# A woven MoE, attention, MoE kernel: one more half step between the second statistics and xn2, and the fifth batch's tile check split around the first tile

### What does this kernel compute?

```python
def _layernorm(x): return (x - mean(x)) / sqrt(var(x) + eps)

def ffn(x):                      # 8 experts, 2 for each row, F = 512
    scores = x @ gate_w.T
    mult1, mult2, idx = _sparse_mixer_top2(scores, 0.01)
    for e in range(8):
        w_tok = mult1 * (idx[:, 0] == e) + mult2 * (idx[:, 1] == e)
        out += w_tok[:, None] * ((silu(x @ w1[e].T) * (x @ w3[e].T)) @ w2[e].T)

def attn(x):                     # 4 heads of 32, linear attention with relu
    q, k, v = relu(q), relu(k), [v, 1]
    vk = einsum('bhdn,bhne->bhde', v, k)
    out = einsum('bhde,bhen->bhdn', vk, q)
    return (out[:-1] / (out[-1:] + 1e-15)) @ W_proj.T + b_proj

x = x + 0.5 * ffn(layernorm(x))          # layer 0 of the names below
x = x + attn(layernorm(x))
x = x + 0.5 * ffn(layernorm(x))          # layer 1 of the names below
```

### What was edited?

Every stage behind the statistics of `x2` (from `xn2_rows` on) gets a number greater by one on every engine; `y_sum`, `x_and_experts`, `x2_stats`, `batch_rstd2` and `x_and_bias` keep theirs. In layer 0's check of five batches, the first half (`early_ranks`, `early_places`) goes from u = 6 to u = 5, ahead of the first tile's gate and up products; the second half (`early_lists`, `early_tables`) stays behind them. Six idle products (`keep_busy(6)`) behind it go.

```diff
@@ gpsimd @@
             weave(step, rest,
-                  (scatter_group(3), 20), (scatter_group(2), 19), (scatter_group(1), 18), (scatter_group(0), 17),
-                  (batch_rstd, 9), (x_and_bias, 2), (batch_rstd2, 1))
+                  (scatter_group(3), 21), (scatter_group(2), 20), (scatter_group(1), 19), (scatter_group(0), 18),
+                  (batch_rstd, 10), (x_and_bias, 2), (batch_rstd2, 1))
@@ scalar @@
-                rest += [(lambda e=e: write_pad(0, e), 19 + e), (lambda e=e: write_pad(1, e), START[NB - 1] + 17 + e)]
+                rest += [(lambda e=e: write_pad(0, e), 19 + e), (lambda e=e: write_pad(1, e), START[NB - 1] + 18 + e)]
             weave(step, rest,
-                  (routing_tanh, 14), (scores_copy, 12), (xnT_copy, 11), (attT_copy, 7), (kv_copy, 4),
-                  (q_copy, 4), (xn2T_copy, 3))
+                  (routing_tanh, 15), (scores_copy, 13), (xnT_copy, 12), (attT_copy, 8), (kv_copy, 5),
+                  (q_copy, 5), (xn2T_copy, 4))
@@ vector @@
-            rest = ((lambda: early_places(0, 5), 6), (lambda: early_tables(0, 5), 6), (lambda: route_top(last_b, 0), 7),
+            rest = ((lambda: early_places(0, 5), 5), (lambda: early_tables(0, 5), 6), (lambda: route_top(last_b, 0), 7),
...
             weave(step, rest,
-                  (last(late_tables, 1), 18), (last(late_places, 1), 17),
-                  (check(early_tables, 1), 18), (check(early_places, 1), 17),
-                  (place_sums, 16), (slot_rows, 16), (known, 16), (place_rows, 15),
-                  (route_choose, 14), (route_count, 14), (route_top, 13),
-                  (xn_rows, 10), (x3_stats, 9), (x3, 8), (att_den, 6), (att_div, 6), (kv_mask, 5),
-                  (xn2_rows, 2), (x2_stats, 1), (y_sum, 0), (x_and_experts, 0))
+                  (last(late_tables, 1), 19), (last(late_places, 1), 18),
+                  (check(early_tables, 1), 19), (check(early_places, 1), 18),
+                  (place_sums, 17), (slot_rows, 17), (known, 17), (place_rows, 16),
+                  (route_choose, 15), (route_count, 15), (route_top, 14),
+                  (xn_rows, 11), (x3_stats, 10), (x3, 9), (att_den, 7), (att_div, 7), (kv_mask, 6),
+                  (xn2_rows, 3), (x2_stats, 1), (y_sum, 0), (x_and_experts, 0))
@@ tensor @@
-            weave(step, ((lambda: early_ranks(0, 5), 6), (lambda: early_lists(0, 5), 6), (lambda: keep_busy(6), 6), (lambda: ranks(last_b, 0), 12),
+            weave(step, ((lambda: early_ranks(0, 5), 5), (lambda: early_lists(0, 5), 6), (lambda: ranks(last_b, 0), 12),
...
-                  (last(late_lists, 1), 18), (check(early_lists, 1), 18),
-                  (last(late_ranks, 1), 17), (check(early_ranks, 1), 17), (group_rows, 16), (ranks, 15),
-                  (scores, 12), (xn_transposes, 11), (project, 8),
-                  (att_transposes, 7), (attend, 6), (kv_sum, 5), (kv_in, 4), (q_in, 4), (xn2_transposes, 3))
+                  (last(late_lists, 1), 19), (check(early_lists, 1), 19),
+                  (last(late_ranks, 1), 18), (check(early_ranks, 1), 18), (group_rows, 17), (ranks, 16),
+                  (scores, 13), (xn_transposes, 12), (project, 9),
+                  (att_transposes, 8), (attend, 7), (kv_sum, 6), (kv_in, 5), (q_in, 5), (xn2_transposes, 4))
```

More of the change, by code:

```diff
@@ L100 @@
 assert all(b2 - b1 >= 3 for b1, b2 in zip(START, START[1:]))
-assert all(START[m - 1] + 18 < 2 * (STEP0[1] + c - 2)
+assert all(START[m - 1] + 19 < 2 * (STEP0[1] + c - 2)
            for m, c in zip([m for m, _ in CHECKS[1]] + [NB], (0,) + tuple(c for _, c in CHECKS[1])))
```

### Where does the old version spend its time?

How to read it: one execution, slowest core, us unless ns; L and a number is a source line. 1 busy time by engine, 2 the same in 40 slices (tenths; PEclk the granted TensorE clock), 3 DMA queues, 4 the chain that set the end, 5 groups by cost and what they waited for, 6 DMA issues and landing times.

```text
span 309.3 us, 7759 instructions
## 1 busy us (share of the span) xinstructions
PE 269.6 (87%) x2293; PEld 257.6 (83%) x2293; DVE 163.8 (53%) x742; ACT 123.5 (40%) x325; POOL 160.0 (52%) x198
## 2 busy tenths in 40 slices
PE   0746899999999999999778898989999999999930
PEld 0535799999999999999777797979999999999920
DVE  7876366412221374888968677685663222221442
ACT  3733234344444445353332434334343444444410
POOL 5576554777333353454676746566477333333330
PEclk9999999999999999999999999999999999999995
DMA  5995795896776887434333666544568577767653
GB/s 140 371 420 226 259 269 199 273 326 220 279 249 241 278 277 255 164 128 143 100 110 109 209 226 229 184 171 158 202 224 276 181 254 258 255 248 248 204 166 100
DMA packets 43449, 68.28 MB, mean 221 GB/s; under 512 B 5616, under 2 KB 29552, under 8 KB 43280
## 3 DMA queue, kind: packets, MB, share of 16 engines
q1 hardware_dynamic: 36016, 57.19, 53.7%
q0 software_dynamic: 4416, 9.12, 8.9%
q10 hardware_dynamic: 2976, 1.46, 1.7%
HBM read 16.79 MB, written 12.15 MB: 94 GB/s over the span
## 4 chain that ended last, share of the span: by engine, by line
PE 73%; DVE 14%; issue 5%; DMA 3%; ACT 2%; ACTq 1%; POOL 0%; SPq 0%; DVEq 0%; POOLq 0%
PE bank L1323 38%; PE bank L1336 18%; PE bank L1208 3%; PE bank L1195 2%; PE bank L1305 2%; PE bank L1389 2%; DVE hT L987 1%; DVE stats L768 1%; PE bank L1404 1%; DMA results<-y,xg 1%; PE bank L1397 1%; ACT xnT L618 1%; DMA Y<-results 1%; DVE half_exp L863 1%; DMA X<-x_in 1%
## 5 line engine op out<-in xcount | busy, mean ns | idle before, releaser
L1323 PE MATMUL bank<-xT,w 128*128 128x128 f32 x1184 | 148.1, 278 | 1.9 <-ACT xT L618 1.4
L1323 PEld LDWEIGHTS bank<-xT,w 128*128 128x128 f32 x1184 | 140.2, 194 | 4.1 <-ACT xT L618 2.8
L530 POOL DMA_INDIRECT results<-y,xg x74 | 72.2, 975 | 72.3 <-ACT y L681 63.1
L987 DVE TENSOR_TENSOR hT<-bank,silu 128x512 f32<-128x512 f32 x74 | 50.9, 688 | 87.2 <-PE bank L1323 80.6
L1336 PE MATMUL bank<-w_sb,hT 128*128 x592 | 78.6, 276 | 0.7 <-ACT y L681 0.7
L523 POOL DMA_INDIRECT sorted_rows<-xrow,slot x64 | 61.9, 967 | 27.6 <-issue 17.3
L1336 PEld LDWEIGHTS bank<-w_sb,hT 128*128 128x128 f32 x592 | 72.1, 192 | 1.5 <-issue 1.1
L618 ACT ACTIVATE silu<-bank 128x512 f32<-128x512 f32 x74 | 44.2, 597 | 40.1 <-PE bank L1323 37.8
L681 ACT ACTIVATE y<-bank,xg 128x128 f32<-128x128 f32 x74 | 27.2, 367 | 39.2 <-PE bank L1336 36.7
L618 ACT ACTIVATE xT<-bank 128x128 f32<-128x128 f32 x74 | 20.6, 278 | 42.2 <-PE bank L1305 37.5
L516 POOL TENSOR_TENSOR rstd<-var_eps,minus_half 128x2 f32<-128x2 f32 (+1 forms) x22 | 16.4, 746 | 36.1 <-DVE var_eps L778 36.1
(11 more groups left out here) (138 smaller groups left out, 248.0 us busy)
## 6 DMA issues: line engine op xcount, KB each, us to landing
w<-w_all SPq DMA_DIRECT2D x74, 512.0 KB, 3.1
xg<-sorted_rows SPq DMA_DIRECT2D x74, 65.0 KB, 2.6
w_all<-w_in SPq DMA_DIRECT2D x2, 2048.0 KB, 14.3
Y<-results SPq DMA_DIRECT2D x15, 256.0 KB, 3.7
w_sb<-w_in SPq DMA_DIRECT2D x1, 2048.0 KB, 21.6
results<-y,xg POOLq DMA_INDIRECT x74, 2.5
sorted_rows<-pad_rows ACTq DMA_DIRECT2D x16, 65.0 KB
X<-x_in SPq DMA_DIRECT2D x8, 128.0 KB, 3.1
```

Of the source, the lines that this page charges most:

```text
L530: g.indirect_dma_start(out=results[f], out_offset=bass.IndirectOffsetOnAxis(ap=xg[f][:, s, C:C + 1].bitcast(I32), axis=0), in_=y[f][:, s, ...
L987: v.tensor_tensor(hT[:, pair(f, c), :], up_ps[:], silu[:, pair(f, c), :], ALU.mult).then_inc(hT_ready[f], 1)
L1323: last = mm(ps[:, cols], w13[f][:, c % WR, i, cols], rows, start=True, stop=True)
```

### How fast was the old version?

| | before |
|---|---|
| time, median of 3 (lowest to highest) | 311.73 us (311.62 to 312.21) |
| the profiled execution's own time | 311.08 us |
| its span | 309.3 us |
| mean granted TensorE clock | 0.986 |
| TensorE matmuls (PE), weight loads (PEld) busy | 269.6 us (87%), 257.6 us (83%) |
| VectorE (DVE), ScalarE (ACT), GpSimd (POOL) busy | 163.8, 123.5, 160.0 us |
| chain that ended last, by engine | PE 73%, DVE 14%, issue 5%, DMA 3%, ACT 2% |
| a tile's load of rows (`xg<-sorted_rows`), issue to landing | 2.6 us, median of 74 |

### Faster or slower?

Slower: a run takes 4.3% more time than it did.

The changed kernel took 325.67 us (median of four, 322.83 to 326.85), the one before 311.97 us beside it. The ratio is 1.0431, 95% interval 1.0396 to 1.0466: 13.4 us slower. The profiled execution took 322.83 us, with a span of 321.1 us, so its trace shows 11.8 us of the loss; it is the fastest of the four, and their mean granted clocks are 0.957 to 0.967 against 0.986 before.

A forecast was written before the change was run, and what follows sets the result against it. The prediction took TensorE, with short waits, to bound the kernel in both places. It summed +2.8 at layer 1's tile 1, -1.5 behind it and +0.1 for pads to +1.4 us: 313.1 us, range 309.3 to 315.5.

The forecast's parts named there:

- the half step: Weave: a half step of tile products between statistics and transposes cuts TensorE's waits for xn2, -3 us in all.
- the sum: Whole kernel: +2.8 us at layer 1's tile 1, -1.5 behind it, +0.1 for layer 1's pads; +1.4 us.
- the early part: Layer 0's check, split, without idle products: gives about 2.2 us back at once, counted as -0.3 us at tile 5.
- a gain of 3.3 us: Strongest way to the other side: batch 5's statistics come early, rstd and scatters hold up no load; 308.4 us.
- Batch 4's wait: Weave: TensorE's wait for batch 4's xn2 should go, part of the -3 us in all.
- Bound by TensorE, with short waits: Early part and weave: TensorE bounds the kernel; in the weave it waits 5.0 us in four pieces for xn2.
- The second tile of batch 2: GpSimd in the weave: scattered behind batch 5's rstd and a send, delaying layer 1's tile 1; +2.8 us.
- 177: Layer 1's tile 1: its load lands near 177, its transpose comes 2.5 to 3.5 us later than before.

### Why the prediction had the direction but a tenth of the loss

The main cause of the 13.4 us is GpSimd's order in the weave. With that order alone put into the kernel before, and no other engine changed, the ratio was 1.043, 13.4 us, the same as for the whole change; with GpSimd's order of before put back into the changed kernel it fell to 1.0097, 3.0 us. Two places make nearly all of it: with one rstd (one over a batch's standard deviation) moved ahead of two scatters, and one tile's scatters ahead of another rstd and a send (the scatter of a tile's results), the changed kernel was at 1.0119, 3.7 us. Three steps of the prediction failed: GpSimd's order was read at one place only, the half step was given a gain that it does not bring, and the clock had no term.

- **What the sum left out: batch 3's rstd.** This is the step that failed first. The prediction read GpSimd's new order at one place of the weave, the second tile of batch 2, and not at the others. At half step u = 73 (a tile takes two; batches are numbered from 0) the same shift puts a bias addition, a send and two more scatters ahead of the rstd that VectorE needs for xrow. Its variance was ready near 155.3 us and it started at 158.93 (153.09 before). Each scatter or send holds GpSimd for 0.96 us, and they start 1.26 us apart. VectorE waited 2.29 us and TensorE 3.19 us. With this rstd alone moved ahead of the two scatters, TensorE's wait was 0.86 us and the loss 3.2 us smaller (ratio 1.0330, 1.0257 to 1.0404).
- **The half step takes 3 us of waits for xn2, the normalized rows of the attention layer, away.** This step failed too. With the early part the prediction counted a gain of 3.3 us where GpSimd holds nothing up; with GpSimd's order of before in the changed kernel the time was 3.0 us longer instead (ratio 1.0097), of which the early part alone measured 0.7 us (ratio 1.0023, 0.9998 to 1.0048). Batch 4's wait, which "should go", was 1.20 us; the four waits of 5.0 us became three of 3.1 us, or 2.7 us with GpSimd's old order. With that old order TensorE's waits of the weave summed to 11.2 us (140 to 240 us) against 9.5 us before: the tile table, xrow and tile 1's rows took back more than xn2 gave. VectorE's stages moved with TensorE's, so that in its own queue the same work still stands ahead of batch 4's xn2, plus one product of a tile: in the changed kernel the rstd for it was done at 151.98 us and xn2 began at 155.18, before at 150.58 and 151.34. The tile table of layer 1's tiles 1 to 4 slid behind batch 5's statistics in the same way: with GpSimd's old order it was written at 170.51 us (167.17 before), TensorE waited 1.93 us for it, and tile 1's weights and rows, loaded behind it at 171.45 and 172.15, came 1.42 us late. How much of the 3.0 us is the table and how much the rest wasn't run apart.
- **Bound by TensorE, with short waits.** The waits were short, but between 145 and 180 us of the kernel before the chain that ended last ran 18.6 of 35.0 us on VectorE and 12.5 us on TensorE. That fits with waits that moved to other places instead of going. In the changed kernel GpSimd's scatters, rstds, sends and bias additions make 33% of that stretch of the chain (16.7, 8.2, 5.9 and 2.1%), where GpSimd had 0% of the whole chain before.
- **The second tile of batch 2 is scattered behind batch 5's rstd and a send; +2.8 us against the kernel before.** The mechanism was right, its size depends on what else is late. With only this scatter put back the changed kernel lost 3.2 us less; with batch 3's rstd already moved ahead, putting it back gave 6.6 us (1.0330 to 1.0119; about 2.7 us either way by the two intervals), and of the kernels that ran, that pair comes closest to what the sum had in mind, with batch 3's rstd not late. With only this scatter put back, tile 1's load came at 178.60 instead of 181.35, held from there on by the tile table (176.99). The place in time was off, 183.13 for tile 1's transpose where 177 was forecast, since all ahead of it was late. The scatter of 178.73 landed and let the load go at 181.35, 2.6 us after its start. The Trainium skill, "DMA: Bandwidth & Descriptors", section "Anatomy of one DMA — SWDGE (gpsimd) path", puts about 2.0 us of a GpSimd DMA down as fixed, most of it the wait until the last byte is confirmed; the trace agrees in kind, with the whole at 2.6 us here (3.9 us before, from 167.40 to 171.28).
- **The early part keeps 0.3 us of 2.2.** The gain was swallowed where the prediction had it, and nothing was kept. The second tile's products stood 2.8 us earlier (37.54 instead of 40.32 us), and in front of tile 5 TensorE waited 2.1 us for its rows (2.4 us in the run with this part alone), since their load starts when the scattered rows have landed: 48.48 us before, 48.77 after. That run's ratio of 1.0023 (0.9998 to 1.0048) excludes even the 0.3 us. Losing the six idle products did no harm there: the granted clock stayed at 1.00.
- **And the clock, for which the sum had no term.** TensorE stood idle for 3.19 us and its granted clock went from 1.00 to 0.50, the lower of its two levels, 1.2 of 2.4 GHz; sixteen gate and up products then took 2.94 us instead of 1.95, four products of the attention layer 1.91 instead of 1.03. After a wait of 1.88 us and little work it fell again, and the next sixteen took 3.01 us. By these rows and the neighbouring ones (1.06 against 0.59, 1.19 against 0.61) the lower clock cost 4.0 us of the span: 0.88 + 0.47 + 0.99 in the first stretch, 0.58 + 1.06 in the second. The Trainium skill, "TensorE: Matmul & The Clock Gate", Part 1, has the clock at one of two levels, 1.2 or 2.4 GHz; the 0.50 of the stretch from 160.5 to 163.5 us agrees, and the 0.64 and 0.65 of others lie between the two, as means over stretches that hold a change would.
- **Why the two causes are more than their sum.** Each mended alone gave 3.2 us back, both together 9.7 us; by the four intervals the 3.3 us more are uncertain by about 3.0. With the rstd ahead, the clock was still at 0.74 and 0.79 from 174 to 188 us; with the scatters ahead, at 0.66 from 158 to 168 us and 0.76 from 178 to 184 us; with both it was 1.00 from 155 to 230 us. The waits hardly differ between the rstd alone and both: TensorE's sum to 12.3 and 12.1 us from 140 to 240 us. But two groups of sixteen gate and up products took 3.30 and 3.34 us at the lower clock with the rstd alone, 2.7 us more than two of 1.95. So a wait that is left, or one that a longer wait had covered, still brings its stretch at half speed. That the clock accounts for the whole of the difference is an argument from these rows, not a run of its own.

### What carries over to other kernels?

When stages are shifted against a fixed rhythm, list the new order of every in-order engine over the whole stretch, for each batch apart: where batches start at unequal distances from each other, the same shift passes other operations in one batch than in the next. Here it put four more ahead of one rstd. Short operations that others wait for (here 0.72 us of rstd) belong ahead of long issues of 1.26 us each that can wait, even on an engine that is half idle. Before a wait of one engine is counted as gained, look at what its releaser has ahead of it in its own queue: here batch 4's xn2 stood 3.2 us behind its rstd on VectorE. A wait on TensorE is priced with what its clock does behind it: here 3.2 us of idle time took 2.3 us more from the products that followed.

### Not expected of the hardware

The granted clock fell from 1.00 to 0.50 after one idle stretch of 3.19 us, while waits of 1.56 and 1.62 us within 4 us of each other in the kernel before left it at 1.00. A fall also came behind a shorter wait: in the changed kernel TensorE worked 0.12 us from 174 to 176 us, with its longest wait there 1.88 us, and the clock of the next 2 us was 0.50. The idle products at the start could go without a fall: the clock was 1.00 from there to the weave in the changed kernel, though TensorE waited 2.08 us at tile 5.
